# A windowed-attention block: reordering the position pieces, the full queries and the weight differences

## The edit

The steps of the second position block are placed at four steps of head 2 instead of three of head 2 and the first of head 3. GpSimd issues the loads of the queries' and keys' constants as soon as the first part of the weights is there, and takes the first four weight differences together, after VectorE's three normalised images. VectorE takes the full queries of the second half of the images before the remainders of the first queries and keys, instead of after the first of them. The total of the work is the same.

```diff
--- before.py
+++ after.py
@@ -90,7 +90,7 @@
 LEAD = 2 * UNITS
 REL_STEPS = {(1, 5): [("relb", 1)],
              (0, 4): [("place_hi", 0, 0)], (1, 0): [("place_lo", 0, 0)], (1, 1): [("place_hi", 0, 1)], (1, 4): [("place_lo", 0, 1)],
-             (2, 1): [("place_hi", 1, 0)], (2, 3): [("place_lo", 1, 0)], (2, 4): [("place_hi", 1, 1)], (3, 0): [("place_lo", 1, 1)]}
+             (2, 0): [("place_hi", 1, 0)], (2, 1): [("place_lo", 1, 0)], (2, 2): [("place_hi", 1, 1)], (2, 4): [("place_lo", 1, 1)]}
 RING = 6
 FC1_AFTER = 9
 
@@ -519,10 +519,11 @@
                         _, hi = weight_columns(w_ab[:, n], wsplit[:, 2 * n])[k]
                         nc.gpsimd.tensor_tensor(to, of, hi, ALU.subtract).then_inc(w_lo, 1)
 
-            weights_lo((0,))
+            pool.wait_ge(qkv_loaded[0], 16)
             pool.dma_start(augq[ROW_MASK[0]:ROWS:STEP], c_queries.unsqueeze(1).to_broadcast([PAD, RING, T])).then_inc(masks_loaded, 16)
             load_constants(slice(1, RING), more_keys_loaded)
-            weights_lo((1,))
+            pool.wait_ge(normed1[0], 3)
+            weights_lo((0, 1))
             pool.wait_ge(rel_loaded, 32)
             pool.wait_ge(misc_loaded, 16)
             pool.wait_ge(tables_zeroed, 1)
@@ -858,8 +859,8 @@
                 nc.vector.scalar_tensor_tensor(qk_lo[:, i, T:], nothing[:, 0:GRID], qk_bias(i), qk_hi[:, i, T:],
                                                ALU.add, ALU.subtract).then_inc(pad_lo_done, 1)
             keys = [key for key in first if key[0] != "norm1"]
-            keys.remove(("qk", 1, 0))
-            keys.insert(keys.index(("qk", 0, 1)) + 1, ("qk", 1, 0))
+            keys.remove(("qk", 0, 1))
+            keys.insert(0, ("qk", 0, 1))
             for key in keys:
                 if key == ("qk", 0, 1):
                     qk_full_part()
```

## The program it belongs to

```python
h = layer_norm(x, ln1_g, ln1_b)
win = window_partition(h)                       # windows of 14 x 14, padded
q, k, v = qkv(win)                              # 12 heads of 16 channels
attn = (q * 16 ** -0.5) @ k.T
attn = attn + rel_h[..., :, None] + rel_w[..., None, :]   # q times the rows of rel_pos_h, rel_pos_w
win = softmax(attn) @ v @ proj_w + proj_b
x = x + window_unpartition(win)
m = gelu(layer_norm(x, ln2_g, ln2_b) @ fc1_w + fc1_b) @ fc2_w + fc2_b
return x + m
```

## The kernel as it stood

| what | before |
|---|---|
| time, median of 3 (lowest to highest) | 148.44 us (147.24 to 148.5) |
| the profiled execution's own time | 147.86 us |
| its span | 146.1 us |
| PE busy | 131.9 us (90%) |
| DVE busy | 91.1 us (62%) |
| ACT busy | 85.4 us (59%) |
| POOL busy | 58.1 us (40%) |
| granted TensorE clock | 1.0 |

### One profiled run, no edit

How to read it: one execution, slowest core, us unless ns; L and a number is a source line. 1 busy time by engine, 2 the same in 40 slices (tenths; PEclk the granted TensorE clock), 3 DMA queues, 4 the chain that set the end, 5 groups by cost and what they waited for, 6 DMA issues and landing times.

```text
span 146.1 us, 3864 instructions
## 1 busy us (share of the span) xinstructions
PE 131.9 (90%) x1473; PEld 107.4 (74%) x1473; DVE 91.1 (62%) x229; ACT 85.4 (59%) x207; POOL 58.1 (40%) x114
## 2 busy tenths in 40 slices
PE   6957969997998997899899998987997999999993
PEld 2324659986876986787778787875884989988992
DVE  0899976746499769867676684604579986700010
ACT  0476997984057848767667687786736275026200
POOL 8486079799986233297510045000006006000000
PEclk9999999999999999999999999999999999999999
DMA  4999991874696462459940000005000000030011
GB/s 126 313 206 242 206 158 48 199 197 150 195 238 184 146 188 66 130 171 267 226 139 1 6 0 3 6 0 138 30 0 0 4 0 0 4 104 4 0 54 54
DMA packets 9362, 15.35 MB, mean 105 GB/s; under 512 B 3152, under 2 KB 6464, under 8 KB 9344
## 3 DMA queue, kind: packets, MB, share of 16 engines
q0 software_dynamic: 2752, 7.91, 23.3%
q1 hardware_dynamic: 5488, 6.45, 15.6%
q10 hardware_dynamic: 1104, 0.74, 1.7%
HBM read 5.94 MB, written 0.79 MB: 46 GB/s over the span
## 4 chain that ended last, share of the span: by engine, by line
PE 67%; DVE 12%; DMA 10%; ACT 5%; issue 3%; ACTq 0%; SPq 0%; DVEq 0%
PE bank L976 19%; PE bank L1202 11%; DMA augq<-nm_row 7%; PE bank L1104 6%; PE bank L1136 6%; PE bank L1000 4%; PE bank L1072 4%; DVE nm L889 4%; PE bank L1077 3%; DMA x_sb<-x 3%; PE bank L1143 2%; PE bank L1189 2%; PE bank L1186 2%; PE bank L1092 2%; PE bank L1154 2%
## 5 line engine op out<-in xcount | busy, mean ns | idle before, releaser
L889 DVE TENSOR_REDUCE nm<-bank 98x2 fp32r<-98x392 f32 (+1 forms) x72 | 39.5, 598 | 16.4 <-PE bank L1078 9.0
L720 ACT ACTIVATE probs<-bank 98x392 f32<-98x392 f32 (+1 forms) x72 | 31.1, 488 | 14.1 <-PE bank L1104 7.9
L1104 PE MATMUL bank<-augq,augk 128*98 128x196 f32 x96 | 18.4, 275 | 1.6 <-DMA augq<-nm_row 1.2
L1072 PE MATMUL bank<-augk,augq 127*98 127x196 f32 x96 | 17.3, 267 | 0.0
L395 POOL DMA_DIRECT2D augk<-qk_hi x24 | 11.8, 491 | 12.8 <-PE bank L1112 12.1
L1202 PE MATMUL bank<-probs,shared 128*128 128x192 f32 x96 | 16.1, 326 | 0.0
L581 POOL TENSOR_TENSOR x_sb<-x_sb,rows 128x192 f32<-128x192 f32 x8 | 4.7, 614 | 28.4 <-DVE xn L449 28.4
L1202 PEld LDWEIGHTS bank<-probs,shared 128*128 128x128 f32 x96 | 15.7, 190 | 0.2
L746 ACT ACTIVATE shared<-bank,cols 128x512 f32<-128x512 f32 x12 | 8.0, 688 | 11.9 <-PE bank L976 11.9
L1104 PEld LDWEIGHTS bank<-augq,augk 128*98 128x98 f32 x96 | 12.2, 164 | 2.8 <-DMA augq<-nm_row 1.7
L976 PE MATMUL bank<-tok,fc_hi_w 128*128 128x256 f32 (+1 forms) x48 | 13.5, 347 | 0.8 <-DVE tok L802 0.5
(11 more groups left out here) (101 smaller groups left out, 261.8 us busy)
## 6 DMA issues: line engine op xcount, KB each, us to landing
augk<-qk_hi POOLq DMA_DIRECT2D x24, 76.2 KB, 2.7
augq<-qk_hi SPq DMA_DIRECT2D x24, 64.0 KB, 3.1
augk<-c_keys POOLq DMA_DIRECT2D x1, 1525.0 KB, 12.5
augq<-rel_hi SPq DMA_DIRECT2D x16, 64.0 KB, 3.0
augq<-rel_lo POOLq DMA_DIRECT2D x16, 64.0 KB, 3.0
augk<-qk_lo POOLq DMA_DIRECT2D x12, 76.2 KB, 2.6
augq<-qk_lo SPq DMA_DIRECT2D x12, 64.0 KB, 3.3
probs<-w_fc SPq DMA_DIRECT2D x1, 576.0 KB, 4.1
```

Of the source, the lines that this page charges most:

```text
L720: nc.scalar.activation(e[0:rows_, at], ps[0:rows_, 0:at.stop - at.start], ACT.Exp, scale=HD ** -0.5).then_inc(drained[b], 1)
L889: nc.vector.tensor_reduce(to, src.rearrange("p (s k) -> p s k", s=2), AX, ALU.max, negate=True).then_inc(drained[b], 1)
L1072: ins = nc.tensor.matmul(ps[0:HALF, half * GRID:(half + 1) * GRID], part(q, u, half), k[:, u * IMG:u * IMG + GRID], start=True, stop=True)
L1104: ins = nc.tensor.matmul(ps[0:HALF, half * GRID:(half + 1) * GRID], part(k, u, half), q[:, u * IMG:u * IMG + GRID], start=True, stop=True)
```

## Expected

The prediction took VectorE to set the relay between VectorE, ScalarE and TensorE before the heads. Its gains, 0.6 + 0.9 + 0.3 = 1.8 us, taken from 148.44 gave 146.6 us, range 145.3 to 148.3.

## Measured

The kernel now needs 1.8% more time.

| what | before | after |
|---|---|---|
| time, median (lowest to highest) | 148.47 us of 4 (147.24 to 149.35) | 150.51 us of 4 (148.9 to 152.48) |
| the profiled execution's own time, its span | 147.86, 146.1 us | 148.9, 147.1 us |
| its mean granted TensorE clock | 1.0 | 0.987 |
| mean granted clock of all four executions after | | 0.987, 0.966, 0.988, 0.977 |

The ratio to before is 1.0179, with a 95% interval from 1.0112 to 1.0245. The ratios in this document leave out executions over 1.5% above the fastest of their kernel, while the medians hold all.

The account below looks back on a forecast made before the run.

Parts of the forecast that it names:

- the third: Head 2: with the pieces moved there, the attention product's 0.5 us wait for the last one goes; counted 0.3 us.
- a late maximum: Head 2: the crowded pieces delay a maximum; part of the strongest opposing case, with no size of its own.
- three costs: Opposing case: differences stop VectorE 2.1 us, key constants delay weights, head 2's maximum comes late; together eat 1.8 us, leaving 148.7.
- The first term: Start: GpSimd's weight differences leave VectorE's normalisation; 0.6 us kept of 1.2, as they may hold up the first remainder.
- The second term: Before the position products: full queries done first end TensorE's 1.14 us standstill; counted 0.9 us, as ScalarE must follow.
- this should stay to the end: Whole kernel: everything behind hangs on the chain before the heads, so the 1.8 us gain should stay, giving 146.6 us.

## Afterwards

### Why the prediction was wrong

It forecast 146.6 us, 1.8 us less than before, as the sum of three gains, and the time was 150.51 us, 1.0179 times before.

The step that failed is the third: that moving the second position block's pieces (its high parts and remainders) into head 2 would give 0.3 us, since the attention product waited 0.5 us for the last of them. The main cause of the slower time is that last remainder. It costs VectorE 1.02 us, and at its new step it stands ahead of a maximum that frees a bank for TensorE. The wait of 0.5 us at the attention product went, and a wait of 0.83 us came ahead of the score and maximum products. The stretch around it, from the second block's position products to head 4's row of maxima, takes 12.96 to 12.97 us at the full clock in five profiles with the remainder at its new step, and 12.30 to 12.37 in four with it at its old one: the place of this remainder alone costs 0.66 us (12.97 - 12.31), and the pieces together lost 0.6 us instead of giving 0.3. Where the clock falls in this stretch, that costs more than the step itself: about a microsecond behind the wait TensorE's granted clock was 0.50, the same 16 attention products took 1.48 us in place of 0.86, and the stretch took 14.43 us, in another execution 15.50. In the profiled execution first measured, a lead of 1.87 us ahead of this stretch met 0.60 us for the pieces, 1.46 for the fallen clock and 0.77 for a later DMA of head 5's row of maxima, which takes 4.20 to 5.41 us over the profiles whatever the kernel; that leaves it 1.0 us behind. On one chip side by side, the changed kernel took 148.61 us and the same kernel with this one remainder put back 146.31 us, 0.9874 of before (0.9801 to 0.9948).

The prediction did name a late maximum, as the last of three costs that together would leave 148.7 us. It gave the late maximum no price of its own, and a fall of TensorE's clock had no place in its sum or its rivals.

The first term, 0.6 us for taking the weight differences out of the normalisation, was right in its mechanism: six normalisations took 2.06 us in place of 3.03, and the first two remainders, now beside the differences, 0.63 us each in place of 0.42, which gives back 0.4. The Trainium skill, in "SBUF — State Buffer", section "Who interferes with whom", states that a VectorE instruction with two SBUF inputs contends with a GpSimd instruction that reads SBUF. By that rule, the remainder beside the differences is such a pair, and the trace agrees: 0.63 us beside them, 0.41 behind them.

The second term, 0.9 us for the full queries, was there where it was counted: the position products follow the projection without the 1.14 us of idle time. The two terms came as counted as far as the position products, which began 1.5 us earlier on the mean (18.80 us in eight profiles with the new start, 20.35 in three with the old). But the prediction's step that this should stay to the end failed too: 0.9 us of it is left at the first products of the heads (29.95 against 30.83). With the start of the change alone, the pieces at their old steps, TensorE got there early and waited 1.42 us for the DMA that brings the position rows; the time was 147.35 us against 147.63 for before on that chip, 0.9999 of it (0.9946 to 1.0052).

That the kernel with the last remainder put back came to 146.31 us, next to the forecast of 146.6, is in part luck: on another chip the same kernel took 146.73 us against 147.63 for before, 0.9952 of it (0.9905 to 1.0).

What is shown and what is not: the 0.66 us of the last remainder is in every profile whose clock stayed full there, and that putting it back takes 2.3 us off was timed on one chip; of that, 1.7 us is there between executions at the full clock too, and only 0.66 of it is accounted for. Kernels with the remainder at its new step were below the full clock in 30 of 38 executions, with it at its old step in 40 of 91. That the clock fell at this wait is in two of three profiles of the changed kernel; in the third it fell behind a wait of 1.36 us for head 5's row of maxima. A pause by itself does not do it: the kernel before paused 0.83 us in the same stretch, at head 3's row of maxima, and its clock stayed full. With the pause of the changed kernel filled by three products that nobody reads, it took 147.71 us and was below the full clock in 6 of 12 executions against 8 of 12, so how much of the 2.3 us is this one pause's clock stays open. So does the size: the changed kernel was 2.0 us over before as first measured, with the clock below full in all four executions, which was in part chance, as 6 of 24 later ones kept the full clock. By the medians on two other chips it was 2.1 and 0.6 us over before, where the ratios are 0.996 and 0.9984 with intervals that hold 1.

### What to carry to other kernels

A wait that a profile charges to one instruction doesn't vanish when that instruction's producer is moved earlier: look at what the producer will stand ahead of in its own engine's queue, and whether that is something the busiest engine needs sooner. Price a pause of TensorE not by its length alone: look also at what the products behind it would cost at half the clock, should it fall. A lead won at the start is worth what is left of it at the next load that all must wait for.

### What the runs showed of the hardware that was not expected

The same pause does not always bring the clock down. With a wait of 0.83 to 0.85 us for a maximum, the clock fell in the middle of the pause in one profile of the changed kernel (at 55.4 us, the pause lasting from 54.96 to 55.81), about 1 us behind it in another, and not there in a third, nor in two profiles of the kernel before with the pieces alone moved. Nor did it fall behind the 0.83 us that the kernel before waits at head 3's row of maxima. The kernel before, too, was below the full clock in 34 of 65 executions. The Trainium skill, in "TensorE: Matmul & The Clock Gate", section "HAM oscillation — how this bites in real kernels", describes a kernel whose products wait for loads and which is throttled wait after wait. The traces agree in part: around waits of 0.83 to 0.85 us the clock went to 0.50 in two profiles and stayed full in others, and it was at 0.50 behind a wait of 1.36 us in one profile and full behind one of 1.44 us in another.

The time of one kernel goes with its mean granted clock: on the second chip the changed kernel took 146.1 us at 0.999 to 1.0, 148.1 us at 0.988 and 151.0 us below 0.98, on the third 147.5, 148.9 and 150.3 us on the mean. But at the full clock alone its four executions on the third chip ran from 145.86 to 148.43 us, so the clock is not the only thing that scatters. A comparison of two orders of the same work is therefore also a comparison of how often each loses the clock.
